# The first layer normalisation of a transformer block: from VectorE to ScalarE, with its scale and shift made on GpSimd

## The edit

ScalarE forms the normalised rows as an activation `Identity` with a scale and a bias per token, x * rstd + (-mean * rstd). GpSimd adds epsilon, negates the mean and multiplies it by the reciprocal deviation; VectorE still forms mean and variance. On ScalarE the normalisation of batch b - 2 stands before the exponentials of batch b; those of the two last batches stand after the first activation of the expert stage and after the fourth.

```diff
             def rstd(b):
-                pool.wait_ge(var1_done, b + 1)
+                pool.wait_ge(mv1_done, b + 1)
+                pool.tensor_scalar(var1[:], mv1[:, :, 1], LN_EPS, None, ALU.add).then_inc(var1_done, 1)
+                pool.tensor_scalar(minus_mean1[:], mv1[:, :, 0], -1.0, None, ALU.mult).then_inc(var1_done, 1)
+                pool.wait_ge(var1_done, 2 * (b + 1))
+                wait_from_1(pool, x1_done, b)
                 pool.tensor_tensor(rstd1[:], var1[:], minus_half[:, 0:TB], ALU.pow).then_inc(rstd1_done, 1)
+                pool.wait_ge(rstd1_done, b + 1)
+                pool.tensor_tensor(shift1[:], minus_mean1[:], rstd1[:], ALU.mult).then_inc(shift1_done, 1)
...
+            def layernorm(b):      # ScalarE
+
+                wait_from_1(act, shift1_done, b + 1)
+                if b == 0:
+                    act.wait_ge(rows_out[3], 16 * 3)
+                for t in range(TB):
+                    last = act.activation(x1[:, TB * b + t, :], res1[:, t, :], ACT.Identity, scale=rstd1[:, t:t + 1], bias=shift1[:, t:t + 1])
+                last.then_inc(x1_done, 1)
...
                 if not first:
                     copy_av(b - 1, 1 - p, 3)
+                if b >= 2:
+                    layernorm(b - 2)
                 if last:
                     high_part(0)
                 exps(4 * b, 0)
...
             copy_av(B - 1, 1, 3)
             silu_of(0, 0)
+            layernorm(B - 2)
             for s, (g, rnd) in enumerate(steps):
                 for u in range(1 if s == 0 else 0, N):
                     silu_of(s, u)
+                    if s == 0 and u == 3:
+                        layernorm(B - 1)
...
                 dve.wait_ge(bn1_done, b + 1)
+                wait_from_1(dve, shift1_done, b)
                 for t in range(TB):
                     last = dve.bn_aggr(mv1[:, t, :], stats1[:, t, :])
                 last.then_inc(mv1_done, 1)
-                dve.wait_ge(mv1_done, b + 1)
-                wait_from_1(dve, rstd1_done, b)
-                dve.tensor_scalar(var1[:], mv1[:, :, 1], LN_EPS, None, ALU.add).then_inc(var1_done, 1)
-
-            def layernorm(b):
-                wait_from_1(dve, rstd1_done, b + 1)
-                for t in range(TB):
-                    last = dve.tensor_scalar(x1[:, bass.ds(b * TB + t, 1), :].rearrange("p o d -> p (o d)"), res1[:, t, :], mv1[:, t, 0:1], rstd1[:, t:t + 1], ALU.subtract, ALU.mult)
-                last.then_inc(x1_done, 1)
```

More of the change, by code:

```diff
@@ L152, in program @@
         rstd1 = sba("rstd1", [P, TB])
+        shift1 = sba("shift1", [P, TB])
+        minus_mean1 = sba("minus_mean1", [P, TB])
         attention.close()
@@ L254, in program @@
         rstd1_done = sem("rstd1_done")
+        shift1_done = sem("shift1_done")
         x1_done = sem("x1_done")
@@ L322, in program @@
         from_1 = {"pe": (oT_done, onT_done, proj_done, av_done, down_done),
-                  "dve": (res1_done, norm_done, x1_done, hid_done, xend_done, bn2_done, var2_done, ysum_done, flo_done),
-                  "act": (silu_done, wT_copied, ms_done),
-                  "pool": (rstd1_done, silu_w_done)}
+                  "dve": (res1_done, norm_done, hid_done, xend_done, bn2_done, var2_done, ysum_done, flo_done),
+                  "act": (silu_done, wT_copied, ms_done, x1_done),
+                  "pool": (shift1_done, silu_w_done)}
         def wait_from_1(eng, s, value):
@@ L1012, in batch @@
                         maxima(b + 1, k)
[L1013 to L1017, removed]
                     if k == 2 and last:
@@ L1091, in _ @@
             normalise(B - 1, 1)
-            layernorm(B - 2)
             unit(0, 1)
@@ L1172, in _ @@
                         low_part(s + 2)
-                    if s == 0 and u == 3:
-                        layernorm(B - 1)
                     if u in (4, 5) and ahead:
```

## What the kernel has to compute

```python
def _layernorm(x, axis=-1, eps=1e-05):
    m = jnp.mean(x, axis=axis, keepdims=True)
    v = jnp.var(x, axis=axis, keepdims=True)
    return (x - m) / jnp.sqrt(v + eps)
...
x = L0_attn_x                                    # (8, 256, 128)
x = _layernorm(x + _L0_attn_ref(x, ...), axis=-1)   # this one
x = _layernorm(x + _L0_ffn_ref(x, ...), axis=-1)
```

## Baseline

| what | value |
|---|---|
| time, median of 3 runs | 319.92 us |
| the profiled execution: its time, its span | 319.77 us, 318.1 us |
| TensorE busy, 0 to 318 us | 294.7 us (93%) |
| VectorE busy | 240.2 us (76%) |
| ScalarE busy | 147.4 us (46%) |
| GpSimd busy | 168.3 us (53%) |
| 61 to 145 us (attention): TensorE, VectorE, ScalarE, GpSimd busy of 84.00 | 79.01, 71.89, 48.65, 45.82 us |
| 145 to 170 us (change of stage): the same of 25.00 | 23.22, 18.92, 12.23, 11.87 us |
| ScalarE copy of 128x256 (L697), mean | 374 ns |
| chain that ended last, by engine | TensorE 70%, VectorE 16%, issue 8%, GpSimd 2%, ScalarE 1% |

### Profiler output for the unedited kernel

How to read it: one execution, slowest core, us unless ns; L and a number is a source line. 1 busy time by engine, 2 the same in 40 slices (tenths; PEclk the granted TensorE clock), 3 DMA queues, 4 the chain that set the end, 5 groups by cost and what they waited for, 6 DMA issues and landing times.

```text
span 318.1 us, 6477 instructions
## 1 busy us (share of the span) xinstructions
PE 294.7 (93%) x2168; PEld 236.1 (74%) x2184; DVE 240.2 (76%) x725; ACT 147.4 (46%) x300; POOL 168.3 (53%) x250
## 2 busy tenths in 40 slices
PE   6899899699999999999989999999999999999990
PEld 3866566447667676677778888988889888888880
DVE  3599887968989999859666486694866849659676
ACT  3633275416675566668443434534345443253410
POOL 3970064916465464674362472725737266287823
PEclk9999999969999999999999999999999999999996
DMA  6766686013233030000514051050501406015102
GB/s 187 238 206 201 207 304 198 12 57 109 70 58 105 4 102 7 1 6 5 198 45 157 0 155 46 17 186 1 191 10 36 166 1 199 4 55 179 33 0 66
DMA packets 27541, 30.38 MB, mean 96 GB/s; under 512 B 3026, under 2 KB 18998, under 8 KB 27510
## 3 DMA queue, kind: packets, MB, share of 16 engines
q1 hardware_dynamic: 27012, 29.75, 29.5%
q10 hardware_dynamic: 498, 0.23, 0.3%
HBM read 22.27 MB, written 7.50 MB: 94 GB/s over the span
## 4 chain that ended last, share of the span: by engine, by line
PE 70%; DVE 16%; issue 8%; POOL 2%; ACT 1%; DMA 1%; ACTq 0%; POOLq 0%; DVEq 0%
PE banks L1367 24%; PE banks L1414 14%; PE banks L1297 7%; PE banks L1326 4%; DVE banks L890 4%; PE banks L1306 3%; PE banks L1310 2%; PE banks L1350 2%; PE banks L1330 2%; PE banks L1295 1%; PE banks L1266 1%; PE banks L1252 1%; POOL silu_w L631 1%; DVE m_split L899 1%; DMA w_in<-in_L_attn_Wq_dram 1%
## 5 line engine op out<-in xcount | busy, mean ns | idle before, releaser
L1367 PE MATMUL banks<-f_hi,up_gate 128*128 128x512 f32 x256 | 96.9, 418 | 0.5 <-ACT silu L790 0.5
L631 POOL TENSOR_TENSOR silu_w<-silu,wb_sb 128x512 f32<-128x512 f32 x48 | 62.4, 1314 | 22.2 <-ACT silu L790 15.7
L790 ACT ACTIVATE silu<-banks,gate_b 128x512 f32<-128x512 f32 x64 | 43.7, 684 | 46.6 <-PE banks L1367 36.7
L1086 DVE SCALAR_TENSOR_TENSOR hid_w<-banks,b_cols,silu_w 128x512 f32<-128x512 f32 x48 | 35.8, 747 | 35.2 <-POOL silu_w L631 30.8
L690 ACT ACTIVATE probs<-banks 128x1024 f32<-128x1024 f32 x64 | 48.4, 808 | 29.3 <-PE banks L1306 29.3
L1367 PEld LDWEIGHTS banks<-f_hi,up_gate 128*128 128x128 f32 x256 | 48.3, 188 | 10.6 <-DVE hid_w L1086 1.8
L890 DVE CUSTOM_DVE_ANT_0 banks<-banks,causal_keys 128x256 f32<-128x256 f32 x128 | 51.0, 451 | 5.2 <-PE banks L1297 5.1
L1414 PEld LDWEIGHTS banks<-down_w,hid_w 128*128 128x128 f32 x384 | 50.1, 191 | 3.9
L1414 PE MATMUL banks<-down_w,hid_w 128*128 128x128 f32 x384 | 50.6, 275 | 0.0
L1367 PE MATMUL banks<-f_lo,up_gate 128*128 128x512 f32 x128 | 50.1, 391 | 0.0
L560 POOL TENSOR_TENSOR step<-step 1x1 f32<-1x1 f32 x64 | 11.7, 183 | 63.0 <-ACT probs L690 63.0
(11 more groups left out here) (181 smaller groups left out, 503.0 us busy)
## 6 DMA issues: line engine op xcount, KB each, us to landing
wb_sb<-w_rows SPq DMA_DIRECT2D x48, 256.0 KB, 4.6
q_st<-qk_rows SPq DMA_DIRECT2D x8, 384.0 KB
k_st<-qk_rows SPq DMA_DIRECT2D x32, 96.0 KB
x_sb<-in_L_attn_x_dram SPq DMA_DIRECT2D x4, 256.0 KB, 4.2
qk_rows<-qk_parts SPq DMA_DIRECT2D x2, 512.0 KB, 3.1
qk_rows<-qk_parts SPq DMA_DIRECT2D x1, 1024.0 KB, 4.7
qk_rows<-xb_sb SPq DMA_DIRECT2D x1, 1024.0 KB, 4.7
qk_rows<-x SPq DMA_DIRECT2D x1, 1024.0 KB, 6.4
```

The lines of the kernel that those rows point to most:

```text
L631: pool.tensor_tensor(silu_w[e % 2][:], silu[e % 2][:], wb_sb[s % 2][:, e, :], ALU.mult).then_inc(silu_w_done, 1)
L790: act.activation(silu[u % 2][:], gate_bank[u % 2], ACT.Silu, bias=gate_b[:, e:e + 1]).then_inc(silu_done, 1)
L1086: dve.scalar_tensor_tensor(out=dst[:], in0=up_bank[u % 2], scalar=up_b, in1=factor[:], op0=ALU.add, op1=ALU.mult).then_inc(hid_done, 1)
L1367: last = pe.matmul(bank, w, f[s % NF][:], start=(k == 0), stop=(k == 2))
```

## Timing with the edit

Change in run time: +1.3%.

The changed kernel took 323.97 us (median of six runs, 322.64 to 325.48) against 319.88 us for the kernel before beside it (318.83 to 320.73): a ratio of 1.0128, 95% interval 1.0101 to 1.0156, or 4.1 us slower. Its profiled execution took 323.36 us with a span of 321.6 us, 3.5 us over the span before.

A forecast was written before the change was run, and what follows sets the result against it. The prediction took TensorE as nearly always busy in mid-attention, with ScalarE's exponentials and GpSimd's product on the chain at the end; -0.75 +0.45 -0.4 +0.75 = +0.05 us gave 320.0 us, between 318.2 and 321.6.

The forecast's parts named there:

- VectorE frees banks sooner in five middle batches: Attention's middle batches: less VectorE work shortens TensorE's wait for a score bank, perhaps 0.15 us real per batch; 0.75 us off.
- ScalarE's exponentials late in the last batch: Last attention batch: ScalarE waits for GpSimd's shift and starts its exponentials, which lie on the chain, about 0.45 us late.
- epsilon operation gone from VectorE's chain: Last batch: VectorE's 0.74 us epsilon operation leaves the chain; the router's gates arrive soon after, so about 0.4 us is gained.
- GpSimd's operations ahead of the first product: After the last batch: GpSimd's three added small operations sit directly before the product on the chain, making it 0.75 us later.
- The named way to slower: Every batch: the shift comes late, ScalarE delays its exponentials 0.5 us in five batches, 322.5 us; slower by over 0.5%: 0.16.

## Review

### Why the prediction was wrong

The forecast was no change, 320.0 us; the kernel took 323.97 us against 319.88 us. **The main cause is two waits put on the chain at the change from attention to experts, one on ScalarE and one on GpSimd (0.84 us each), together with the TensorE clock lost behind the idle stretches they make (some 2.5 of the 4.1 us).** With ScalarE's normalisation of the last attention batch moved behind two groups of exponentials, and GpSimd's scale and shift of the final batch moved behind three products, and all else of the change kept, the kernel took 318.94 us, 0.9983 of the kernel before. With the waits kept and TensorE's idle time filled with matmuls that nobody reads, it took 321.63 us, 1.0051 of the kernel before instead of 1.0128.

Term by term, in us:

| step of the prediction | forecast | measured |
|---|---|---|
| VectorE frees banks sooner in five middle batches | -0.75 | about +0.1 (over four batches) |
| ScalarE's exponentials late in the last batch | +0.45 | +0.84 |
| epsilon operation gone from VectorE's chain | -0.4 | -0.16 |
| GpSimd's operations ahead of the first product | +0.75 | +0.84 |
| TensorE's clock behind the idle stretches | not considered | 1.58 in the profiled run, some 2.5 by the ratios |

- **The step that failed first is the sum's silence on the clock.** The prediction named both waits rightly, and took their cost to be their length; it gave the clock no term. In the changed kernel's profile TensorE idled 1.70 us (0.86 us before) ahead of the transposes of the router's weights; then the granted clock fell to half for some 3.4 us, and a unit of products took 3.86 us instead of 2.28 us. The Trainium skill, page "TensorE: Matmul & The Clock Gate", Part 1, says that the engine's recent activity opens or throttles its clock, and that the monitor runs free of the kernel, so that transitions vary from run to run; the trace agrees: with ScalarE's normalisation alone moved, and with three GpSimd operations alone added to the kernel before, an idle stretch of 1.70 and 1.75 us at the same place left the clock at 1.00, and with GpSimd's work alone moved the clock fell behind the earlier stretch, at 142 us.
- **"VectorE frees a score bank sooner" was credited with 0.75 us and brought nothing.** The wait of 0.36 us on a bank did go, but the weight load behind it still idles 0.26 us, for which the profile shows nothing that it waits for. VectorE waits for TensorE again later in the batch (0.63 us of idleness where it had 0.20 us), and the batch ends with the last maximum after TensorE's last scores, as before. The batches even became a little longer: four of them take 53.20 us (80.38 to 133.58 us) instead of 53.08 us (79.98 to 133.06 us). In these batches ScalarE's exponentials start about 1.87 us after the copy ahead of them, not 1.78 us; that this makes the 0.1 us was not tested by itself.
- **ScalarE's delay was mis-sized by half**, because two activations were put at 0.45 us from a copy of twice as many elements, 374 ns long, and take 0.88 us. The Trainium skill, page "ScalarE: Activation LUTs", section "Rules for kernel authors", budgets about 0.3 us for each activation with a bias per partition and 0.83 ns for each element, an estimate of 0.81 us for the two; the trace agrees to within 0.07 us.
- **The gain from the epsilon operation was mis-sized.** From the last batch's first exponentials to the shared sum the kernel takes 18.74 us now and 18.90 us before, 0.16 us less: ScalarE's table load starts 12.66 us after those exponentials now and 12.65 us before, and its end is on the chain now where VectorE's operations were.
- **GpSimd's delay was right**: 0.84 us for a forecast of 0.75 us. Three such operations added alone to the kernel before delayed the product by 0.87 us and cost 1.9 us in time, of which 1.0 us stays unexplained.
- The named way to slower, exponentials held up by 0.5 us in each middle batch, is not what happened: they start 0.09 us later there.

The waits and the gain sum to +0.84 - 0.16 + 0.84 = 1.5 us, to which the middle batches add 0.1 us; with the idle stretches filled 1.6 us was measured. The other 2.5 us is the clock, shown by the filled stretches. How it divides over the two stretches in runs that were not profiled stays open: filling the second alone gave back 1.6 us. The mean granted clocks, averaged over each kernel's runs, suggest, but don't show, that the second stretch costs the clock only together with the first, ScalarE's. They are 0.976 in the changed kernel, with both stretches, 0.977 with GpSimd's work alone moved, with the first only, and 0.984 with ScalarE's normalisation alone moved, with the second only. The kernel before had 0.983 to 0.984, and the kernel with both stretches filled 0.984. In line with that, moving ScalarE's normalisation alone gave back 2.7 us for a wait of 0.84 us.

### What to carry to other kernels

Moving work off a busy engine pays only where the busy engine's work ends on the chain; here most of VectorE's relief became idleness, while the receivers, idle on average, stood on the chain at the change of stage. So cost a move at every place where the moved helper runs, the last iteration first, and ask what stands next in order behind it: putting the same work behind the work that others wait for took the loss away. And a wait that leaves TensorE idle is priced with the clock that it may lose after it, not with its length alone.

### What the runs showed of the hardware

The clock's fall isn't tied to one place or length of idling. Idle stretches of 1.70 and 1.75 us left it at 1.00 in two profiled runs and were followed by 0.5 in another, and a stretch with TensorE busy 0.97 us of 2 was followed by the fall only after 2 us of full work. One kernel's runs spread with it: with one stretch filled, 320.18 us at a mean granted clock of 0.987 and 323.43 us at 0.974. A part of the spread has nothing to do with the change: in all eight profiles, the one before included, the clock is also at half somewhere between 60 and 72 us, for 3.4 us in two and 6.8 us in six of them, and from the second batch's exponentials to the third's it takes 18.6 us in the two and 19.3 to 19.8 us in the six. The changed kernel's profiled run is one of the two. No table load came with ScalarE's added `Identity` activations between exponentials or ahead of the next `Silu`: two loads in the changed kernel, as before.
